# Attention scores from products of 64 rows in the two halves of TensorE, and values in five chunks of keys that span heads

## The chip, the cores and the metric

The kernel runs on one core of a Trainium2 chip. The metric is the device time of one execution in microseconds; the lower the better. Times in the text are microseconds (us) unless marked ns.

## What is computed

Two layers, each a cross-attention and a feed-forward part, over x of 2 x 2048 tokens of 512 features in float32. The context has 2 x 154 rows. Cut to what matters for the change, the two attentions are:

```python
# layer 0: x = x + xattn0(layernorm(x), ctx)       16 heads of 32
q = split_heads(norm_x @ w_q.T + b_q); k = split_heads(ctx @ w_k.T + b_k); v = split_heads(ctx @ w_v.T + b_v)
w = softmax(q @ k.T / sqrt(32)); attn = merge(w @ v) @ w_o.T + b_o
# layer 1: x = x + xattn1(layernorm(x), ctx)       16 heads of 64
q = split_heads(norm_x @ w_q); k, v = split_heads(ctx @ w_kv)
w = softmax(q @ k.T * 64 ** -0.5)
attn = normalise(relu(merge(w @ v) @ w_out1) @ w_out2) * gamma
```

So per token and head there are 154 scores, a softmax over them and a weighted sum of 154 values. Feed-forward 0 has a gated part and a retrieval over 2048 experts; feed-forward 1 is a butterfly network, folded into matrices by the kernel.

## The kernel before, in words

`build` runs six stages in sequence: `prepare`, `attention(0)`, `ffn0`, `attention(1)`, `fuse` and `ffn1`. Inside a stage each engine has its own program, ordered by semaphores that are written by hand. Tensors go from stage to stage through scratch memory in DRAM.

`prepare` projects the context once. For the keys it stores `kz`: per head a block of 128 partitions x 154 keys, in which only the head's own 32 (layer 0) or 64 (layer 1) partitions are filled, by ScalarE (line 256), and the rest are zeros from GpSimd's memsets (line 204). The values are stored with a column of ones per head, in `vm` for the first 128 keys and `vr` for the remaining 26 (`REM`). The products for those 26 rows (line 239) use 26 weight columns of the array, all the others 128.

`attention` runs over 8 blocks of 512 tokens (4 tiles of 128). In a block PE transposes the normalised input (line 657), projects the queries (line 669, or split products at line 315 in layer 0), runs the score phase of 16 units, transposes its output (line 722) and does the output projections (lines 730, 738, 315). A unit is one tile of 128 tokens and one group of 4 heads. A unit goes through these steps:

- `scores(u)` on PE: two products of 128 rows x 308 columns (two heads of 154 keys), line 685. As the keys' blocks are zero elsewhere, the weights are always all 128 partitions of `qT`. Each product writes one of the two banks of the unit's buffer; there are two such buffers.
- `shift(u)` on VectorE: the maximum of each head (line 835) and its subtraction (line 840) into `probs`.
- ScalarE: the exponential of the first 128 keys of each head in place (line 786), and that of the 26 remaining ones into `tails` (line 787).
- `turn(u)` on PE: four transposes of 128 x 128 (line 695) and one of the 104 tail columns (line 696); ScalarE copies them to `ptS` (lines 781, 782).
- `weigh(u)` on PE: one product of 104 rows over all four heads' remaining values (line 703), and four products of one head each with the first 128 keys (line 705), all added up in one bank.
- `normalise(u)` on VectorE: the reciprocal of the sums and the multiplication (lines 848, 850).

PE's loop issues `scores(u)`, `turn(u-2)`, `weigh(u-3)`, and VectorE's `shift(u)`, `normalise(u-3)`. A float32 product is two PE instructions with a weight load each in the profile, so that the two products of a unit are "x4".

SP loads the next block's keys and values in `load_kv` (lines 597 to 602): one DMA for `kz`, one for `vm`, four for `vr`. It does so once the last unit of the block has been normalised; PE waits for them ahead of the next block's first scores (line 676). Behind it on SP's queue come the store of the block's output and the next input's load.

Of the kernel before, what the change touches and what calls it, by code (L numbers as in the profile page):

```python
# [35 lines left out]
GROUPS = HEADS // GH  # L36
UNITS = TILES * GROUPS
# [93 lines left out]
def prepare(nc, a, s):  # L131

    with ExitStack() as ctx:
# [10 lines left out]
        kz = [sb(f"kz{i}", [P, BATCH, HEADS, CTX]) for i in range(2)]  # L144
        dks = (32, 64)
        vm = [sb(f"vm{i}", [P, BATCH, HEADS, dks[i] + 1]) for i in range(2)]
# [17 lines left out]
        k_steps = lambda n: sum(P // dks[q[1]] for q in jobs[:n] if q[0] == "k")  # L164
# [4 lines left out]
        with nc.Block() as block:  # L169
            @block.sync  # L170
            def _(sp):
# [29 lines left out]
            def _(pool):  # L201
                pool.memset(keyz[:, :, :], 0.0).then_inc(zeroed, 1)
                for layer in range(2):
                    pool.memset(kz[layer][:, :, :, :], 0.0).then_inc(zeroed, 1)
# [39 lines left out]
            def _(act):  # L244
                act.wait_ge(loaded, 5 * 16)
                act.wait_ge(zeroed, 7)
                for n, (kind, layer, b, i) in enumerate(jobs):
                    if kind != "k":
                        continue
                    dk = dks[layer]  # L250
                    per = P // dk
                    act.wait_ge(made, n + 1)
                    for j in range(per):
                        rows = slice(j * dk, (j + 1) * dk)
                        bias = bk0[rows, i:i + 1] if layer == 0 else 0.0
                        last = act.activation(kz[layer][rows, b, i * per + j, :], banks[n % 8][rows, 0:CTX],
                                              ACT.Identity, bias=bias)
                        last.then_inc(k_done, 1)
# [255 lines left out]
def attention(nc, a, s, layer, x_in, x_out):  # L514
# [12 lines left out]
    with ExitStack() as ctx:  # L527
# [17 lines left out]
        kz = sb("kz", [P, HEADS, CTX])  # L545
        vm = sb("vm", [P, HEADS, VW])
        vr = sb("vr", [GH * REM, GROUPS, GH, VW])
        probs = [sb(f"probs{i}", [P, GH, CTX]) for i in range(4)]
        tails = [sb(f"tails{i}", [P, GH * REM]) for i in range(4)]
# [27 lines left out]
        ps = lambda name, shape: ctx.enter_context(nc.psum_tensor(f"{pre}_{name}", shape, F32))  # L577
        score = Ring(sem, "score", [ps(f"score{i}", [P, 2, 512]) for i in range(2)], UNITS)
# [6 lines left out]
        with nc.Block() as block:  # L585
            @block.sync
            def _(sp):
# [7 lines left out]
                sp.wait_ge(z["vr_zeroed"], 1)  # L595

                def load_kv(b):
                    sp.dma_start(kz[:, :, :], s["kz"][layer][b].rearrange("a p n -> (a p) n")).then_inc(z["kv_loaded"], 16)
# [41 lines left out]
            def _(pe):  # L640
                pe.wait_ge(z["id_step"], 2)
                with pe.Fori(0, BLOCKS) as it:
# [33 lines left out]
                    pe.wait_ge(z["kv_loaded"], (it + 1) * 16 * (2 + GH))  # L676

                    def scores(u):
# [3 lines left out]
                        for half in range(2):  # L682
                            f = g * CG + half * (CG - 1)
                            h = g * GH + 2 * half
                            last = pe.matmul(score.buf(u)[:, half, 0:2 * CTX], qT[:, f, t * P:(t + 1) * P],  # L685
                                             kz[:, h:h + 2, :], start=True, stop=True)
                        last.then_inc(score.full(u), 1)

                    def turn(u):
                        pe.wait_ge(z["exp_done"], (it * UNITS + u + 1) * 2)  # L690
# [1119 lines left out]
```

## Time and profile before

| | |
|---|---|
| median of 3 runs | 4872.57 us (4870.12 to 4874.43) |
| the profiled execution: time, span | 4869.21 us, 4867.4 us |
| TensorE (PE) busy | 4470.1 us, 92% |
| TensorE weight loads (PEld) busy | 3463.4 us, 71% |
| VectorE (DVE) busy | 2455.8 us, 50% |
| ScalarE (ACT) busy | 1398.0 us, 29% |
| GpSimd (POOL) busy | 347.6 us, 7% |
| mean granted clock of TensorE | 0.963 |
| line 685, all score products | 321.1 us, 1024 instructions |

Attention 0 runs from about 94 to 830 us of the span, attention 1 from about 2918 to 4000 us. Until some 500 us GpSimd works on the butterfly's matrices beside attention 0. The profile is of one execution; each row of a timeline gives the start, the length from the first start to the last end of merged instructions, the engine, line and tiles, and in brackets the engine's idle time before it and what ended that.

### The profile page before, as it was taken

To read this page: it belongs to the slowest core of one execution; us is meant where nothing else is said; L and a number is where in the kernel's file an instruction comes from. 1 tells how busy PE (TensorE), PEld (TensorE's weight loads), DVE (VectorE), ACT (ScalarE), POOL (GpSimd) and SP (SyncE) were. 2 spreads that over 40 slices of the span, in tenths; PEclk is the share of its full clock that TensorE was granted. 3 is DMA by queue.
4 is the path that set the end of the run, shared out by engine and by line. 5 is a ranking of instruction groups with operands and counts; after the bars stand their busy time and mean duration, and the time that the engine had idled before them with its cause. 6 is when DMAs were issued, how large, how long until landed. Compare 5 with 4: busy or idle time off the path is not lost. (4 is left out here: it accounts for less than half of the span.)

```text
span 4867.4 us, 58413 instructions
## 1 busy us (share of the span) xinstructions
PE 4470.1 (92%) x20624; PEld 3463.4 (71%) x20624; DVE 2455.8 (50%) x5865; ACT 1398.0 (29%) x2620; POOL 347.6 (7%) x140
## 2 busy tenths in 40 slices
PE   6787897879999999999999998999999985999999
PEld 3676776668888888888888875555555553788887
DVE  2566565768666666666666633443333341222222
ACT  2343343314121212121212113332332222333232
POOL 2988000000000000000000000000000000000000
PEclk8898998989999999999999999999999997999999
DMA  6444112627454545455545542110111119400100
GB/s 228 179 175 164 65 52 85 244 100 270 164 200 169 196 168 199 169 191 177 191 169 186 184 149 100 42 41 26 41 41 41 41 38 362 183 26 26 52 26 34
DMA packets 162417, 631.93 MB, mean 130 GB/s; under 512 B 22372, under 2 KB 23396, under 8 KB 125900
## 3 DMA queue, kind: packets, MB, share of 16 engines
q1 hardware_dynamic: 156204, 571.07, 33.0%
q0 software_dynamic: 3744, 50.33, 2.6%
q10 hardware_dynamic: 2304, 8.39, 0.4%
q8 instruction: 96, 1.57, 0.1%
q14 instruction: 69, 0.57, 0.0%
HBM read 515.79 MB, written 113.95 MB: 129 GB/s over the span
## 5 line engine op out<-in xcount | busy, mean ns | idle before, releaser
L315 PE MATMUL ff_work<-ff_xnT_s,ff_w_s 128*128 128x512 f32 x4608 | 1102.1, 393 | 2.6 <-issue 1.9
L315 PEld LDWEIGHTS ff_work<-ff_xnT_s,ff_w_s 128*128 128x128 f32 x4608 | 873.4, 190 | 185.8 <-issue 2.8
L315 PE MATMUL ff_acc<-ff_w_s,ff_hid_s 128*128 128x512 f32 x3072 | 761.1, 397 | 0.0
L315 PEld LDWEIGHTS ff_acc<-ff_w_s,ff_hid_s 128*128 128x128 f32 x3072 | 573.0, 190 | 117.2
L1365 DVE TENSOR_TENSOR ff_hid_s<-ff_hid,ff_hid_s 128x512 fp32r<-128x512 f32 x256 | 176.8, 691 | 617.2 <-ACT ff_hid_s L1277 616.1
L835 DVE TENSOR_REDUCE at_mx<-at_score 128x4 f32<-128x616 f32 x256 | 204.2, 798 | 473.5 <-PE at_score L685 473.5
L315 PE MATMUL ff_work<-ff_room,ff_wexp 128*128 128x512 f32 x1536 | 368.3, 390 | 1.6 <-DVE ff_room L1723 1.6
L315 PE MATMUL ff_acc<-ff_wcon,ff_room 128*128 128x512 f32 x1536 | 368.6, 390 | 0.0
L685 PE MATMUL at_score<-at_kz,at_qT 128*128 128x308 f32 x1024 | 321.1, 439 | 25.7 <-ACT at_qT L762 14.7
L1733 DVE TENSOR_TENSOR ff_room<-ff_act,ff_room 128x512 fp32r<-128x512 f32 x128 | 88.7, 693 | 501.3 <-ACT ff_room L1700 501.3
L315 PEld LDWEIGHTS ff_work<-ff_room,ff_wexp 128*128 128x128 f32 x1536 | 289.6, 189 | 62.2 <-issue 2.0
L315 PEld LDWEIGHTS ff_acc<-ff_wcon,ff_room 128*128 128x128 f32 x1536 | 287.8, 188 | 59.4
L1304 ACT ACTIVATE ff_silu<-ff_work,ff_bg 128x512 f32<-128x512 f32 x128 | 88.3, 690 | 772.3 <-PE ff_work L315 772.2
L705 PEld LDWEIGHTS at_acc<-at_vm,at_ptS 128*128 128x128 f32 x2048 | 258.9, 191 | 7.8
L705 PE MATMUL at_acc<-at_vm,at_ptS 128*128 128x33 f32 (+1 forms) x2048 | 253.3, 267 | 0.0
L685 PEld LDWEIGHTS at_score<-at_kz,at_qT 128*128 128x128 f32 x1024 | 176.0, 191 | 81.0 <-issue 24.6
L669 PE MATMUL at_acc<-at_xnT,at_wq 128*128 128x512 f32 x512 | 223.5, 597 | 5.9 <-ACT at_xnT L762 5.9
L730 PE MATMUL at_acc<-at_qT,at_wo 128*128 128x512 f32 x512 | 221.6, 593 | 5.9 <-ACT at_qT L762 5.9
L1304 ACT ACTIVATE ff_silu<-ff_work 128x512 f32<-128x512 f32 x128 | 76.6, 598 | 506.7 <-PE ff_work L315 506.7
L1695 ACT ACTIVATE ff_act<-ff_work,ff_bh 128x512 f32<-128x512 f32 x128 | 88.4, 690 | 447.6 <-PE ff_work L315 447.5
L840 DVE TENSOR_TENSOR at_probs<-at_score,at_mx 128x616 f32<-128x616 f32 x256 | 204.6, 799 | 8.8
L781 ACT COPY at_ptS<-at_pt 128x512 f32<-128x512 f32 x256 | 149.6, 584 | 191.5 <-PE at_pt L696 191.2
(180 smaller groups left out, 5656.0 us busy)
## 6 DMA issues: line engine op xcount, KB each, us to landing
ff_w_s<-scratch_w1s SPq DMA_DIRECT2D x112, 1024.0 KB, 4.8
ff_w_s<-scratch_w2s SPq DMA_DIRECT2D x224, 512.0 KB, 3.5
ff_w_s<-scratch_w1s SPq DMA_DIRECT2D x112, 512.0 KB, 3.5
at_bw<-in_up_w POOLq DMA_DIRECT2D x11, 2048.0 KB, 7.5
at_bw<-in_down_w POOLq DMA_DIRECT2D x11, 2048.0 KB, 7.5
at_kz<-scratch_kz SPq DMA_DIRECT2D x16, 1232.0 KB
ff_xin<-scratch_x SPq DMA_DIRECT2D x17, 1024.0 KB, 6.5
scratch_x<-at_xres SPq DMA_DIRECT2D x16, 1024.0 KB, 4.5
```

The costliest lines, as they stand in the source:

```text
L315: last = pe.matmul(out, lhsT(x), rhs(y), start=start and k == 0, stop=stop and k == 2)
L669: last = pe.matmul(bank[:, :], wq[:, c, f * P:(f + 1) * P], xnT[:, c, :], start=c == 0, stop=c == DC - 1)
L685: last = pe.matmul(score.buf(u)[:, half, 0:2 * CTX], qT[:, f, t * P:(t + 1) * P], kz[:, h:h + 2, :], start=True, stop=True)
L705: last = pe.matmul(bank[:, j * VW:(j + 1) * VW], pT[:, j, :], vm[:, g * GH + j, :], start=False, stop=j == GH - 1)
L730: last = pe.matmul(bank[:, :], wo[:, c, f * P:(f + 1) * P], oT[:, c, :], start=c == 0, stop=c == FT - 1)
L781: act.copy(ptS[n % 2][:, 0:GH, :], pt.buf(n)[:, 0, :].rearrange("p (j k) -> p j k", j=GH)).then_inc(pt.free(n), 1)
L835: st.give(dve.tensor_reduce(m.rearrange("p (a b) -> p a b", a=2), sc.rearrange("p a (b k) -> p a b k", b=2), AX.X, ALU.max))
L840: dve.tensor_tensor(out, sc.rearrange("p a (b k) -> p a b k", b=2), top, ALU.subtract).then_inc(score.free(u), 1)
L1304: act.activation(silu[u % 2][:, :], work[at["first", u] % 4][:, :], ACT.Silu, bias=bias).then_inc(z["silu_done"], 1)
L1365: dve.tensor_tensor(hid_s[u % 4][:, 1, :], hid[u % 2][:, :], hid_s[u % 4][:, 0, :].bitcast(F32), ALU.subtract).then_inc(z["hid_ready"], 1)
L1695: act.activation(act_out[i % 2][:, :], work.buf(i)[:, :], ACT.Gelu, bias=bh[:, i:i + 1]).then_inc(work.free(i), 1)
L1733: dve.tensor_tensor(h[:, 1, :], act_out[i % 2][:, :], h[:, 0, :].bitcast(F32), ALU.subtract).then_inc(z["hid_ready"], 1)
```

## The change

Keys. `kz` becomes `[128, FT, PAIR, 154]`, with FT the number of 128-row query tiles (4 and 8) and PAIR 2 in layer 0 and 1 in layer 1. In layer 0 the two heads of each half of 64 partitions lie side by side, with zeros in the other head's 32 partitions; in layer 1 there are no zeros. A score product now takes 64 partitions of `qT` and of `kz`: in layer 0 two products of 308 columns per unit, in layer 1 four of 154 columns. The half r of the partitions writes bank r.

Values. The four heads' 154 keys are taken as one row of 616 and cut in five chunks (four of 128, one of 104), so one exponential covers all and `tails` goes. Chunk products have the values of the one or two heads that lie in the chunk, with zeros where the other head's keys are. `SEGMENTS` lists the eight pieces (chunk, place in it, head, first partition, first key, count): 128; 26 and 102; 52 and 76; 78 and 50; 104 partitions. The tile `v` is zeroed once by VectorE.

```diff
+PAIR = (2, 1)
+CHUNKS_V = -(-GH * CTX // P)
+HEADS_OF = [range(P * k // CTX, (min(P * (k + 1), GH * CTX) - 1) // CTX + 1) for k in range(CHUNKS_V)]
+SEGMENTS = [(k, j - HEADS_OF[k].start, j, max(j * CTX - k * P, 0), max(k * P - j * CTX, 0),
+             min((j + 1) * CTX, (k + 1) * P) - max(j * CTX, k * P)) for k in range(CHUNKS_V) for j in HEADS_OF[k]]
...
-        kz = [sb(f"kz{i}", [P, BATCH, HEADS, CTX]) for i in range(2)]
+        kz = [sb(f"kz{i}", [P, BATCH, HEADS * dks[i] // P, PAIR[i], CTX]) for i in range(2)]
...
-                        for name, t in (("kz", kz), ("vm", vm), ("vr", vr)):
-                            sp.dma_start(s[name][layer][b], t[layer][:, b, :, :].rearrange("p h k -> p (h k)")).then_inc(stored, 16)
+                        for to, t in ((s["v"][layer][b, 0:P, :], vm), (s["v"][layer][b, P:, :], vr)):
+                            sp.dma_start(to, t[layer][:, b, :, :].rearrange("p h k -> p (h k)")).then_inc(stored, 16)
+                        sp.dma_start(s["kz"][layer][b], kz[layer][:, b, :, :, :].rearrange("p f j k -> p (f j k)")).then_inc(stored, 16)
...
-                    for j in range(per):
-                        rows = slice(j * dk, (j + 1) * dk)
+                    for j in range(4 if layer == 0 else 1):
+                        rows = slice(j * 32, (j + 1) * 32) if layer == 0 else slice(0, P)
...
+        by_bank = (lambda p: p.rearrange("p (r q) k -> p r q k", r=2), lambda p: p.rearrange("p (q r) k -> p r q k", r=2))[layer]
...
-                    sp.dma_start(vm[:, :, :], s["vm"][layer][b].rearrange("a p n -> (a p) n")).then_inc(z["kv_loaded"], 16)
-                    src = s["vr"][layer][b].rearrange("a p (g j v) -> (a p) g j v", g=GROUPS, j=GH)
-                    for j in range(GH):
-                        sp.dma_start(vr[REM * j:REM * (j + 1), :, j, :], src[:, :, j, :]).then_inc(z["kv_loaded"], 16)
+                    src = s["v"][layer][b].rearrange("a k (g j v) -> (a k) g j v", g=GROUPS, j=GH)
+                    for k, place, j, row, key, n in SEGMENTS:
+                        sp.dma_start(v[row:row + n, :, k, place, :], src[key:key + n, :, j, :]).then_inc(z["kv_loaded"], 16)
...
-                        for half in range(2):
-                            f = g * CG + half * (CG - 1)
-                            h = g * GH + 2 * half
-                            last = pe.matmul(score.buf(u)[:, half, 0:2 * CTX], qT[:, f, t * P:(t + 1) * P],
-                                             kz[:, h:h + 2, :], start=True, stop=True)
+                        for f in range(g * CG, (g + 1) * CG):
+                            for r in range(2):
+                                rows, q = slice(64 * r, 64 * (r + 1)), f % CG
+                                last = pe.matmul(score.buf(u)[:, r, q * CTX:(q + PAIR[layer]) * CTX],
+                                                 qT[rows, f, t * P:(t + 1) * P], kz[rows, f, :, :], start=True, stop=True)
...
-                        p = probs[u % 4]
-                        for j in range(GH):
-                            pe.transpose(pt.buf(u)[:, 0, j * P:(j + 1) * P], p[:, j, 0:P], ident[:, :])
-                        pe.transpose(pt.buf(u)[0:GH * REM, 1, 0:P], tails[u % 4][:, :], ident[:, :]).then_inc(pt.full(u), 1)
+                        p = probs[u % 4][:, :, :].rearrange("p j k -> p (j k)")
+                        for k in range(CHUNKS_V):
+                            n = min(P, GH * CTX - k * P)
+                            last = pe.transpose(pt.buf(u)[0:n, k // 4, k % 4 * P:(k % 4 + 1) * P], p[:, k * P:k * P + n], ident[:, :])
+                        last.then_inc(pt.full(u), 1)
...
-                        pe.matmul(bank[:, 0:GH * VW], pT[0:GH * REM, GH, :], vr[:, g, :, :], start=True, stop=False)
-                        for j in range(GH):
-                            last = pe.matmul(bank[:, j * VW:(j + 1) * VW], pT[:, j, :], vm[:, g * GH + j, :],
-                                             start=False, stop=j == GH - 1)
+                        for k in (1, 3, 0, 2, 4):
+                            j, n, heads = HEADS_OF[k].start, min(P, GH * CTX - k * P), len(HEADS_OF[k])
+                            last = pe.matmul(bank[:, j * VW:(j + heads) * VW], pT[0:n, k, :], v[0:n, g, k, 0:heads, :],
+                                             start=k == 1, stop=k == CHUNKS_V - 1)
...
-                            act.activation(p[:, :, 0:P], p[:, :, 0:P], ACT.Exp).then_inc(z["exp_done"], 1)
-                            act.activation(tails[u % 4][:, :].rearrange("p (j k) -> p j k", j=GH), p[:, :, P:CTX],
-                                           ACT.Exp).then_inc(z["exp_done"], 1)
+                            act.activation(p[:, :, :], p[:, :, :], ACT.Exp).then_inc(z["exp_done"], 1)
...
-                        out = probs[u % 4][:, :, :].rearrange("p (a b) k -> p a b k", a=2)
+                        out = by_bank(probs[u % 4][:, :, :])
```

## Rows read from the trace of the kernel before

**Rows 1.** The page: the span, and each engine's busy time.
```profile
span 4867.4 us, 58413 instructions
PE 4470.1 (92%) x20624; PEld 3463.4 (71%) x20624; DVE 2455.8 (50%) x5865; ACT 1398.0 (29%) x2620; POOL 347.6 (7%) x140
```
**Rows 2.** Busy time by stretch, all engines, one score phase of each layer.
```profile
core 0: us, PE busy (x) PEld busy (x) DVE busy (x) ACT busy (x) POOL busy (x), PEclk, DMA share, GB/s
677.30:717.00 39.70, 38.69 (x259) 32.95 (x259) 29.65 (x55) 23.19 (x58) 0.00 (x0) 1.00 0.00 0
3229.00:3277.00 48.00, 46.77 (x304) 40.01 (x302) 34.64 (x64) 25.36 (x65) 0.00 (x0) 1.00 0.00 0
```
**Rows 3.** Timeline of one unit's round in layer 0, block 5.
```profile
622.12 1.28 PE L685 MATMUL at_score<-at_kz,at_qT 128*128 128x308 f32 x4
...
622.46 0.94 PE L685 MATMUL at_score<-at_kz,at_qT 128*128 128x308 f32 x3
...
622.40 0.63 ACT L786 ACTIVATE at_probs<-at_probs 128x512 f32<-128x512 f32 x1 [0.37 <-DVE at_probs L840]
...
622.94 0.27 ACT L787 ACTIVATE at_tails<-at_probs 128x104 f32<-128x104 f32 x1
...
623.24 0.60 PE L695 MATMUL at_pt<-at_ident,at_probs 128*128 128x128 f32 x4
623.44 0.80 DVE L835 TENSOR_REDUCE at_mx<-at_score 128x4 f32<-128x616 f32 x1 [0.61 <-PE at_score L685]
...
623.79 0.39 PE L703 MATMUL at_acc<-at_vr,at_ptS 104*128 104x132 f32 x2
...
624.01 0.98 PE L705 MATMUL at_acc<-at_vm,at_ptS 128*128 128x33 f32 x8
...
624.83 1.28 PE L685 MATMUL at_score<-at_kz,at_qT 128*128 128x308 f32 x4
...
625.25 0.29 DVE L850 TENSOR_TENSOR at_o<-at_acc,at_rz 128x128 f32<-128x128 f32 x1
```
**Rows 4.** Timeline of one unit's round in layer 1.
```profile
3242.34 1.25 PE L685 MATMUL at_score<-at_kz,at_qT 128*128 128x308 f32 x4
...
3243.43 0.60 PE L695 MATMUL at_pt<-at_ident,at_probs 128*128 128x128 f32 x4
...
3243.98 0.60 PE L703 MATMUL at_acc<-at_vr,at_ptS 104*128 104x260 f32 x2
...
3244.42 1.00 PE L705 MATMUL at_acc<-at_vm,at_ptS 128*128 128x65 f32 x8
...
3245.26 1.25 PE L685 MATMUL at_score<-at_kz,at_qT 128*128 128x308 f32 x4
```
**Rows 5.** Groups by line and form: products of 154 columns in preparation.
```profile
L232 PE MATMUL prep_ps<-prep_ctxT,prep_wkv 128*128 128x154 f32 x128 | 17.2, 294 | 0.0
```
**Rows 6.** Timeline in preparation, where 128 weight columns become 26 and back.
```profile
22.12 0.19 PEld L239 LDWEIGHTS prep_ps<-prep_wv,prep_ctxT 128*128 128x128 f32 x1 [0.24 <-issue]
22.55 1.13 PE L239 MATMUL prep_ps<-prep_wv,prep_ctxT 128*128 128x512 f32 x2
...
23.07 0.10 PEld L239 LDWEIGHTS prep_ps<-prep_wv,prep_ctxT 128*26 128x26 f32 x1 [0.76 <-issue]
...
26.10 0.59 PE L239 MATMUL prep_ps<-prep_wv,prep_ctxT 128*26 128x512 f32 x1
...
26.62 0.19 PEld L232 LDWEIGHTS prep_ps<-prep_ctxT,prep_wk 128*128 128x128 f32 x1 [0.84 <-issue]
...
26.85 0.43 PE L232 MATMUL prep_ps<-prep_ctxT,prep_wk 128*128 128x154 f32 x2
```
**Rows 7.** Timeline of SP's DMA issues for a block, and the scores that use them.
```profile
641.18 0.33 SPq L598 DMA_DIRECT2D at_kz<-scratch_kz  x1
641.70 0.33 SPq L599 DMA_DIRECT2D at_vm<-scratch_vm  x1
642.22 4.07 SPq L602 DMA_DIRECT2D at_vr<-scratch_vr  x4
...
677.40 2.34 PE L685 MATMUL at_score<-at_kz,at_qT 128*128 128x308 f32 x8 [0.96 <-ACT at_qT L762]
```

More of the change, by code:

```diff
@@ L163, in prepare @@
                 jobs += [("fold", 0, 0, c) for c in range(DC)]
-        k_steps = lambda n: sum(P // dks[q[1]] for q in jobs[:n] if q[0] == "k")
+        k_steps = lambda n: sum((4, 1)[q[1]] for q in jobs[:n] if q[0] == "k")
         v_steps = lambda n: sum(q[0] != "k" for q in jobs[:n])
@@ L203, in _ @@
                 for layer in range(2):
-                    pool.memset(kz[layer][:, :, :, :], 0.0).then_inc(zeroed, 1)
+                    pool.memset(kz[layer][:, :, :, :, :], 0.0).then_inc(zeroed, 1)
                     pool.memset(vm[layer][:, :, :, dks[layer]:], 1.0).then_inc(zeroed, 1)
@@ L249, in _ @@
                         continue
-                    dk = dks[layer]
-                    per = P // dk
                     act.wait_ge(made, n + 1)
-                    for j in range(per):
-                        rows = slice(j * dk, (j + 1) * dk)
+                    for j in range(4 if layer == 0 else 1):
+                        rows = slice(j * 32, (j + 1) * 32) if layer == 0 else slice(0, P)
                         bias = bk0[rows, i:i + 1] if layer == 0 else 0.0
-                        last = act.activation(kz[layer][rows, b, i * per + j, :], banks[n % 8][rows, 0:CTX],
-                                              ACT.Identity, bias=bias)
-                        last.then_inc(k_done, 1)
+                        act.activation(kz[layer][rows, b, i, j % 2, :], banks[n % 8][rows, 0:CTX],
+                                       ACT.Identity, bias=bias).then_inc(k_done, 1)
             @block.vector
@@ L544, in attention @@
         qT = sb("qT", [P, FT, BLOCK])
-        kz = sb("kz", [P, HEADS, CTX])
-        vm = sb("vm", [P, HEADS, VW])
-        vr = sb("vr", [GH * REM, GROUPS, GH, VW])
+        kz = sb("kz", [P, FT, PAIR[layer], CTX])
+        v = sb("v", [P, GROUPS, CHUNKS_V, 2, VW])
         probs = [sb(f"probs{i}", [P, GH, CTX]) for i in range(4)]
-        tails = [sb(f"tails{i}", [P, GH * REM]) for i in range(4)]
         ptS = [sb(f"ptS{i}", [P, GH + 1, P]) for i in range(2)]
@@ L594, in _ @@
                     sp.dma_start(wo[:, :, :], a["wo0"].rearrange("(c p) n -> p c n", p=P)).then_inc(z["wo_loaded"], 16)
-                sp.wait_ge(z["vr_zeroed"], 1)
+                sp.wait_ge(z["v_zeroed"], 1)
                 def load_kv(b):
-                    sp.dma_start(kz[:, :, :], s["kz"][layer][b].rearrange("a p n -> (a p) n")).then_inc(z["kv_loaded"], 16)
-                    sp.dma_start(vm[:, :, :], s["vm"][layer][b].rearrange("a p n -> (a p) n")).then_inc(z["kv_loaded"], 16)
-                    src = s["vr"][layer][b].rearrange("a p (g j v) -> (a p) g j v", g=GROUPS, j=GH)
-                    for j in range(GH):
-                        sp.dma_start(vr[REM * j:REM * (j + 1), :, j, :], src[:, :, j, :]).then_inc(z["kv_loaded"], 16)
+                    sp.dma_start(kz[:, :, :, :], s["kz"][layer][b].rearrange("a p n -> (a p) n")).then_inc(z["kv_loaded"], 16)
+                    src = s["v"][layer][b].rearrange("a k (g j v) -> (a k) g j v", g=GROUPS, j=GH)
+                    for k, place, j, row, key, n in SEGMENTS:
+                        sp.dma_start(v[row:row + n, :, k, place, :], src[key:key + n, :, j, :]).then_inc(z["kv_loaded"], 16)
                 load_kv(slice(0, 1))
@@ L675, in _ @@
                     made(U_PV - 1)
-                    pe.wait_ge(z["kv_loaded"], (it + 1) * 16 * (2 + GH))
+                    pe.wait_ge(z["kv_loaded"], (it + 1) * 16 * (1 + len(SEGMENTS)))
                     def scores(u):
@@ L1749, in build @@
     scratch = lambda name, shape: nc.dram_tensor("scratch_" + name, shape, F32).ap()
-    s = {"kz": [scratch(f"kz{i}", (BATCH, P, HEADS * CTX)) for i in range(2)],
-         "vm": [scratch(f"vm{i}", (BATCH, P, HEADS * (dk + 1))) for i, dk in enumerate((32, 64))],
-         "vr": [scratch(f"vr{i}", (BATCH, REM, HEADS * (dk + 1))) for i, dk in enumerate((32, 64))],
+    s = {"kz": [scratch(f"kz{i}", (BATCH, P, HEADS * dk // P * PAIR[i] * CTX)) for i, dk in enumerate((32, 64))],
+         "v": [scratch(f"v{i}", (BATCH, CTX, HEADS * (dk + 1))) for i, dk in enumerate((32, 64))],
          "fold": scratch("fold", (P, 2 * DC * D)),
```

4 lines of the change are left out of this document (2 added, 2 removed).

## The prediction

> **What bounds the kernel now.** I read the page's engine shares first, then the score phases by stretch, then the timeline of one unit in each layer, and last the preparation stage, the one place before the change where TensorE alters the part of its array that an instruction uses. TensorE (PE) is busy 92% of the span [rows 1]. In the phases that the change touches it is busy 38.7 of 39.7 us (layer 0) and 46.8 of 48.0 us (layer 1) at a granted clock of 1.00, while VectorE has 29.7 and 34.6 us and ScalarE 23.2 and 25.4 us [rows 2]. So PE's own sequence sets the end there. There are 16 such phases (8 blocks in each of two layers) of 16 units each, 256 units.
>
> The timeline of one unit in layer 0 shows PE going round every 2.71 us (622.12 to 624.83): four score instructions 1.12 us (two products; a float32 product is two instructions), five transposes 0.55 us, the remainder rows' product 0.22 us, and the four products of 33 columns 0.82 us, eight instructions at 0.10 us each [rows 3]. VectorE's work for a unit, from the maximum at 623.44 to the end of the multiply at 625.54, is 2.10 us, and it waits 0.61 us for the scores. So there are 0.6 us to gain before VectorE takes over. In layer 1 the round is 2.92 us: scores 1.09, transposes 0.55, the remainder product (260 columns) 0.44, the four of 65 columns 0.84 [rows 4].
>
> **What the change does to the scores.** The first score instruction takes 0.34 us and the other three 0.26 us each [rows 3]. That is the rate of 308 columns streamed twice at 2.4 GHz, plus 0.08 us for the first weight load, which nothing hides because the 33-column products ahead are themselves paced by their loads. Afterwards each product uses 64 rows of the array. Layer 0 keeps two products of 308 columns, one in each half. Layer 1 gets four products of 154 columns.
>
> How much may run together is not in this trace, for no product of it uses half the rows; the bounds are none (1.12 us) and all (0.34 + 0.26 = 0.60 us). I take a value between. The order is A-high, A-low, B-high, B-low. If instructions start in order, A-low has to wait for A-high (same half), and B-high, queued behind it, can only run beside A-low; B-low then runs alone. That makes three slots in place of four: 0.34 + 0.26 + 0.26 = 0.86 us, a saving of 0.26 us per unit.
>
> The Trainium skill (TensorE: Matmul & The Clock Gate, Part 3) says that products in different row groups start some nanoseconds apart, but that matmuls start and end strictly in program order; by its first half alone the score stage would be 0.60 us, by both halves it is 0.86 us. No row here shows either.
>
> In layer 1 there are eight instructions of 154 columns. Alone they take 17.2/128 = 0.134 us each [rows 5]. Staggered as above they need five slots, 0.67 us. But each has a weight load, and loads followed each other at 0.10 us in the 33-column stretch [rows 3]; eight of them and the last stream take 8 x 0.103 + 0.13 = 0.95 us. Loads, not streams, would set the pace. Saving: 0.14 us (bounds: 0.03 us slower with no overlap, 0.49 us faster if the loads of the two halves overlap too).
>
> **The cost of changing the array's shape.** In preparation PE goes from products with 128 weight columns to products with 26. Instructions there follow at 0.43 us. The last wide one starts at 22.55 and has streamed by 22.98; the next load starts only at 23.07, though loads normally run one instruction ahead (22.12 belongs to the one starting at 22.55). The way back is the same: 26.10 + 0.43 = 26.53, load at 26.62, and the second instruction at 26.85 puts the first at 26.72 [rows 6]. So a change of shape lets PE run empty: 0.09 us until the load, and 0.19 us until columns flow where the load of 128 columns is exposed. A load of 104 columns (among the transposes) and one of 104 rows (the remainder product) show no such gap, the sequence 623.24 to 624.01 runs on at 0.11 us an instruction [rows 3]. I take the same price for a change between 128 and 64 rows, with bounds nothing and 0.5 us for a pair. Each unit gets a pair of them. Going in, the score load now waits for the last small product to stream (0.03 us in layer 0, 0.05 in layer 1) and for the 0.09 us; its exposure is paid already. Coming out, the transposes' load is no longer hidden: 0.19 us. A pair costs 0.31 us in layer 0 and 0.33 us in layer 1.
>
> The Trainium skill (TensorEngine Tiling (Array Packing), Key Properties) states that a change of the tiling mode drains TensorE, while changing only the tile does not. The trace agrees for columns [rows 6]; for rows no run here shows it yet. By the rule each unit pays a pair, without it nothing, and that is the rival named third below.
>
> **Weighted values.** The five chunk products replace one remainder product and four head products. The columns add to the same (264 and 520), the instructions too (ten). In layer 0 all are paced by their loads: 1.04 us before, ten at 0.10 after, no change. In layer 1, 0.44 + 0.84 = 1.28 us become ten of at most 130 columns at the 0.11 us that the 128-column transposes show [rows 4]: 1.10 us, a saving of 0.18 us (bounds 0 and 0.25).
>
> **ScalarE and VectorE.** One exponential over 616 columns replaces two, which ran from 622.40 to 623.21, 0.81 us [rows 3]. From 0.63 us for 512 and 0.27 for 104 columns, 616 take 0.72 us. ScalarE isn't the bound, so the 0.09 us count only once a phase, at its end: 16 x 0.09 = 1.4 us. VectorE's operations keep their sizes; only the order in which layer 1 writes heads changes. I take nothing for it.
>
> **Loads on SP.** load_kv issues 9 DMAs in place of 6 (keys, and eight segments of values in runs of 132 or 260 bytes). Now the six take 641.18 to 646.29, the four strided ones 4.07 us, and the first score of the next block comes at 677.40 [rows 7]. Eight segments cost 8.1 us by the piece, or 24 us if the price goes with the number of runs (2464 against 416). Both are under the 36 us that stand free; the output store queued behind them on SP is at worst a few microseconds late, and only the load of the next input follows from it. Keys shrink to half. In preparation the memsets and half of layer 1's key copies go away, beside PE's products. I take 1 us for its shorter last store. Cost of the loads: 0, if their cover goes, what exceeds 36 us times 14.
>
> **The sum.** All 16 units of a phase save on their scores; the first two score stages run back to back and the last ones have none beside them, so 14 pairs of changes remain. Layer 0: 8 x (14 x 0.31 - 16 x 0.26) = +1.4 us. Layer 1: 8 x (14 x 0.33 - 16 x (0.14 + 0.18)) = -4.0 us. Phase ends -1.4, preparation -1. Sum -5 us. The profiled execution has a span of 4867.4 us and took 4869.2 us; the median of the three runs is 4872.6 us, 3.4 us above it. Against the median the forecast is 4867 us. Its own spread comes from the pair's price, known to some 0.1 us, times 224: 4845 to 4890.
>
> **The rivals.**
> 1. The halves overlap in full, with the changes of shape. Layer 0 then saves 0.52 us per unit: 8 x (4.34 - 8.32) = -32 us; with layer 1 as above -38 us, 4834 us; -83 us if loads overlap too. For it: the two products use different banks. Against it: the order of the queue, above.
> 2. Slower: no overlap, with the changes. Layer 0: 8 x 14 x 0.31 = +35 us; layer 1: 8 x (14 x 0.33 + 16 x (0.03 - 0.18)) = +18 us; with the rest +50 us, 4922 us. It decides as soon as overlap gives less than some 0.27 us per unit of layer 0. For it: four loads and streams per product pair still pass one queue, and every small product in this trace is paced by its loads.
> 3. A change of rows drains nothing. Then the savings stand alone: 128 x 0.26 + 128 x 0.32 = 74 us and the ends: 4795 us; with full overlap 4762 us (a unit of 2.19 us is still above VectorE's 2.10), with none about 4848 us. For it: 104 rows or columns pass without a gap. Against it: both lie above half of the array; 26 columns, below it, do show the gap [rows 6].
> 4. The nine loads come late, and each block waits. It needs more than 36 us; 0.02.
>
> **How the numbers follow.** Forecast 0.47, full overlap 0.16, no overlap 0.15, no drain 0.20, loads 0.02. This kernel can be told from no change at about 0.2%, 10 us. Of the forecast's 0.47, 0.16 lies over 10 us faster, 0.18 within, 0.13 slower. Faster: 0.16 + 0.16 + 0.20 = 0.52; same 0.18; slower 0.13 + 0.15 + 0.02 = 0.30. The range leaves out full overlap without drain and the far ends of the pair's price: 4785 to 4925 us.
>
> **What would show it.** In the timeline of a unit: the first weight load of the scores 0.09 us or more after the last small product has streamed, and a gap before the first transpose; the third score instruction starting beside the second (stagger), beside the first (full), or 0.26 us after it (none). The round should be 2.76 us in layer 0 and 2.93 in layer 1. The values' products of layer 1 should take 1.10 us. A wait of PE for the key and value loads would be the fourth rival. What would make me wrong most likely is the pair's price, which I carry over from columns to rows.

## The result and the profile after

The changed kernel takes 4788.61 us (median of 4 runs, 4784.56 to 4795.34), the kernel before 4871.34 us (4 runs, 4864.58 to 4874.43). The ratio is 0.9833, with a 95% interval of 0.9816 to 0.985: 83 us faster. That lies inside the predicted range, near its low end, and 78 us below the forecast of 4867 us. The direction was right and the size was not. What happened is the far end of the first rival: the two halves overlap in full, their weight loads too, and the changes of shape are paid (-83 us). The lines below are picked from the views; those between them are left out.

The profiled execution took 4790.82 us, its span is 4789.0 us and its mean granted clock 0.961 (before: 4869.21, 4867.4 and 0.963). From the page of the changed kernel, the rows that answer to [rows 1], and of section 5 the scores, the values, the exponential and the maximum:

```profile
span 4789.0 us, 59229 instructions
PE 4375.6 (91%) x21136; PEld 3380.3 (71%) x21136; DVE 2473.8 (52%) x5865; ACT 1370.6 (29%) x2348; POOL 343.4 (7%) x140
...
L841 DVE TENSOR_REDUCE at_mx<-at_score 128x4 f32<-128x616 f32 x256 | 204.3, 798 | 401.8 <-PE at_score L691 392.9
...
L713 PE MATMUL at_acc<-at_v,at_ptS 128*128 128x66 f32 (+5 forms) x2560 | 309.4, 269 | 0.0
...
L691 PE MATMUL at_score<-at_kz,at_qT 64*128 64x154 f32 (+1 forms) x1536 | 200.3, 368 | 34.3 <-DVE at_probs L846 19.3
...
L794 ACT ACTIVATE at_probs<-at_probs 128x616 f32<-128x616 f32 x256 | 183.6, 717 | 84.3 <-DVE at_probs L846 82.6
```

PE is busy 94.5 us less, and its score products take 200.3 us instead of 321.1, with 1536 instructions instead of 1024. VectorE still waits for PE's scores ahead of its maxima (392.9 us in all), so PE's sequence still sets the pace inside a phase. Only the first three distances between maxima are VectorE's own, 1.54 us each before and after. One exponential takes 717 ns, against the 0.72 us foretold.

Layer 0, one unit's round. Row by row it answers to [rows 3]; the first fence is the timeline, and the second has rows of the same stretch from narrower windows, in which fewer instructions are merged:

```profile
602.35 0.30 PEld L691 LDWEIGHTS at_score<-at_kz,at_qT 64*128 64x128 f32 x4
602.36 0.79 PE L691 MATMUL at_score<-at_kz,at_qT 64*128 64x308 f32 x4
603.07 0.52 PEld L702 LDWEIGHTS at_pt<-at_ident,at_probs 128*128 128x128 f32 x5 [0.42 <-issue]
603.08 0.77 PE L702 MATMUL at_pt<-at_ident,at_probs 128*128 128x128 f32 x5
603.19 0.80 DVE L841 TENSOR_REDUCE at_mx<-at_score 128x4 f32<-128x616 f32 x1 [0.22 <-PE at_score L691]
603.68 1.20 PE L713 MATMUL at_acc<-at_v,at_ptS 128*128 128x66 f32 x10
604.81 0.79 PE L691 MATMUL at_score<-at_kz,at_qT 64*128 64x308 f32 x4
```

```profile
602.12 0.19 PEld L713 LDWEIGHTS at_acc<-at_v,at_ptS 104*128 104x128 f32 x1
602.35 0.19 PEld L691 LDWEIGHTS at_score<-at_kz,at_qT 64*128 64x128 f32 x2
602.36 0.53 PE L691 MATMUL at_score<-at_kz,at_qT 64*128 64x308 f32 x2
602.46 0.19 PEld L691 LDWEIGHTS at_score<-at_kz,at_qT 64*128 64x128 f32 x2
602.72 0.43 PE L691 MATMUL at_score<-at_kz,at_qT 64*128 64x308 f32 x2
```

The rows show the two products' instructions in pairs: two loads from 602.35, two from 602.46, two streams from 602.36 and two from 602.72. Two slots of 0.26 us then follow each other where before there were four, and with the first load in front the scores are through at 602.72 + 0.26 = 602.98, 0.63 us after their first load. The shape changes show too. The last load before the scores is at 602.12. With 0.11 us for the load and twice 33 columns at 2.4 GHz its instruction has streamed by about 602.26 (an estimate), and the scores' load comes only at 602.35: 0.09 us. The transposes' load comes at 603.07, again 0.09 us after the last column. The round is 2.45 us (602.36 to 604.81), before 2.71.

Layer 1 of the changed kernel, timeline, answering to [rows 4]:

```profile
3197.74 0.56 PEld L691 LDWEIGHTS at_score<-at_kz,at_qT 64*128 64x128 f32 x8
3197.74 0.80 PE L691 MATMUL at_score<-at_kz,at_qT 64*128 64x154 f32 x8
3198.46 0.77 PE L702 MATMUL at_pt<-at_ident,at_probs 128*128 128x128 f32 x5
3199.07 1.23 PE L713 MATMUL at_acc<-at_v,at_ptS 128*128 128x130 f32 x10
3200.22 0.80 PE L691 MATMUL at_score<-at_kz,at_qT 64*128 64x154 f32 x8
```

Eight loads are over within 0.56 us, where eight in a row at the old 0.10 us would take more than 0.8. The stage is 0.72 us (3197.74 to 3198.46), before 1.09. It is 0.11 us of first load, four slots of 0.134 and 0.09 of shape change, 0.73 in sum. The values take 1.15 us instead of 1.28. The round is 2.48 us, before 2.92.

Where the span's 78.4 us went, from the starts of the maxima in both traces. The first maximum comes 3.4 us earlier (142.60 to 139.22); the first input load of attention 0 is 2.5 us earlier, where the forecast had 1, but `order_aabb` and `paired_middle`, which have the same preparation, show only 1.0 and 1.3. The eight score phases of layer 0, first maximum to last, shrink from 299.9 to 274.8 us in sum (-25.1), those of layer 1 by 5.4 us each (40.0 to 34.6; -43.6 in sum). The seven stretches between phases of layer 1 lose 9.2 us in sum (mostly 92.9 to 91.7 each), with the same 23.9 us at the lower clock. Those of layer 0 grow by 5.5 us (355.6 to 361.1). The rest, -2.6 us, lies between the layers and behind.

What grows in layer 0 are the first three stretches (177.7 to 185.4 us), those in which GpSimd works beside; the last four shrink by 2.3 us. In the first three PE waits 44.3 us for VectorE's sum of the output and the residual (line 878), before 37.8 (line 872). That sum frees PE's banks, and it stands behind two of VectorE's operations that are slow there. One of them is the addition of the output's bias. Its rows in the first stretch before, in the first stretch after, and in the fifth stretch after, where GpSimd is done:

```profile
L865 DVE TENSOR_TENSOR at_xres<-at_xres,at_bo 128x512 f32<-128x512 f32 x4 | 11.5, 2930 | 0.0
L871 DVE TENSOR_TENSOR at_xres<-at_xres,at_bo 128x512 f32<-128x512 f32 x4 | 15.5, 3932 | 0.0
L871 DVE TENSOR_TENSOR at_xres<-at_xres,at_bo 128x512 f32<-128x512 f32 x4 | 2.5, 684 | 0.0
```

The instruction is the same, and takes 2.93, 3.93 and 0.68 us. So most of what came back between these phases is a wait for VectorE where GpSimd runs at the same time. No run isolates GpSimd's part. The lower clock has a share too: 78.5 us of the three stretches against 68.3.

The loads, from the SP timeline and PE's first scores of the next block, answering to [rows 7]:

```profile
627.16 0.33 SPq L605 DMA_DIRECT2D at_kz<-scratch_kz  x1
627.71 7.72 SPq L608 DMA_DIRECT2D at_v<-scratch_v  x8
645.03 0.37 SPq L636 DMA_DIRECT2D scratch_x<-at_xres  x1
663.58 1.31 PE L691 MATMUL at_score<-at_kz,at_qT 64*128 64x308 f32 x8 [0.96 <-ACT at_qT L770]
```

Eight pieces are issued in 7.72 us; nothing waits for them. The first scores waited for ScalarE's copy of the queries, as before, and in all 16 blocks this wait is about as long as before (0.96 us in layer 0, 0.87 in layer 1).

### The profile page after: what moved, and what is told of

Read it like the earlier page. It is cut to its first block and busy times, and to the rows that moved or that the text cites. A ratio compares the mean times of both kernels' runs of the same rounds, so it can differ in the third digit from the quotient of the medians.

```text
span 4789.0 us, 59229 instructions
## 1 busy us (share of the span) xinstructions
PE 4375.6 (91%) x21136; PEld 3380.3 (71%) x21136; DVE 2473.8 (52%) x5865; ACT 1370.6 (29%) x2348; POOL 343.4 (7%) x140
## 5 line engine op out<-in xcount | busy, mean ns | idle before, releaser
L841 DVE TENSOR_REDUCE at_mx<-at_score 128x4 f32<-128x616 f32 x256 | 204.3, 798 | 401.8 <-PE at_score L691 392.9
L713 PE MATMUL at_acc<-at_v,at_ptS 128*128 128x66 f32 (+5 forms) x2560 | 309.4, 269 | 0.0
L713 PEld LDWEIGHTS at_acc<-at_v,at_ptS 128*128 128x128 f32 (+1 forms) x2560 | 304.8, 191 | 0.0
L691 PE MATMUL at_score<-at_kz,at_qT 64*128 64x154 f32 (+1 forms) x1536 | 200.3, 368 | 34.3 <-DVE at_probs L846 19.3
L794 ACT ACTIVATE at_probs<-at_probs 128x616 f32<-128x616 f32 x256 | 183.6, 717 | 84.3 <-DVE at_probs L846 82.6
L702 PE MATMUL at_pt<-at_ident,at_probs 128*128 128x128 f32 (+1 forms) x1280 | 196.2, 284 | 8.4 <-ACT at_ptS L790 8.4
```

The source lines that it names most:

```text
L691: last = pe.matmul(score.buf(u)[:, r, q * CTX:(q + PAIR[layer]) * CTX], qT[rows, f, t * P:(t + 1) * P], kz[rows, f, :, :], start=True, sto ...
L702: last = pe.transpose(pt.buf(u)[0:n, k // 4, k % 4 * P:(k % 4 + 1) * P], p[:, k * P:k * P + n], ident[:, :])
L713: last = pe.matmul(bank[:, j * VW:(j + heads) * VW], pT[0:n, k, :], v[0:n, g, k, 0:heads, :], start=k == 1, stop=k == CHUNKS_V - 1)
L794: act.activation(p[:, :, :], p[:, :, :], ACT.Exp).then_inc(z["exp_done"], 1)
L841: st.give(dve.tensor_reduce(m.rearrange("p (a b) -> p a b", a=2), sc.rearrange("p a (b k) -> p a b k", b=2), AX.X, ALU.max))
```

## The experiments

Each ratio is to the kernel before, run in the same batch. Differences between two changed kernels that were run in different batches are taken from the medians and are good to a few us. The cuts of code show the lines that matter. Rounds below are distances between maxima at full clock, median of a layer; phases run from the first to the last maximum. Before they are 2.705 us and 37.5 us in layer 0, 2.918 and 40.0 in layer 1; in the changed kernel 2.453 and 34.2, 2.487 and 34.6.

**Each half of the change alone.** `scores_only` is the changed kernel with the values as before:

```diff
-for k in (1, 3, 0, 2, 4): ... pe.matmul(bank[...], pT[0:n, k, :], v[0:n, g, k, 0:heads, :], ...)
+pe.matmul(bank[:, 0:GH * VW], pT[0:GH * REM, GH, :], vr[:, g, :, :], start=True, stop=False)
+for j in range(GH): ... pe.matmul(bank[:, j * VW:(j + 1) * VW], pT[:, j, :], vm[:, g * GH + j, :], ...)
```

> The scores as products of 64 rows alone; values, tails and the two exponentials as in the kernel before. Theory: the halves run at the same time, weight loads too, and each unit pays one pair of shape changes (0.31 us). Then the score stage alone saves 0.52 - 0.31 = 0.2 to 0.26 us per unit in layer 0 and 0.25 in layer 1: 4806 to 4818 us. Rival (the stagger of the prediction, and a gain that comes from the values and the exponential): about 4865 us.

Measured: 4830.24 us, ratio 0.9914 (0.9897 to 0.993). Rounds 2.457 and 2.703. That is 12 us above the expected band. The saving per round is there (0.25 and 0.215 us), but the stretches between the phases take 10.7 us more than before, 5.1 in layer 0 and 5.6 in layer 1, where 44.4 us in place of 23.9 are at the lower clock.

`values_only` is the changed kernel with the keys' layout and the scores as before:

```diff
-for f in range(g * CG, (g + 1) * CG): for r in range(2): pe.matmul(..., qT[rows, f, ...], kz[rows, f, :, :])
+for half in range(2): pe.matmul(score.buf(u)[:, half, 0:2 * CTX], qT[:, f, ...], kz[:, h:h + 2, :])
```

> The five chunks and the single exponential alone; keys with their zeros and the products of 128 rows as in the kernel before. Theory: layer 1 saves 0.18 us per unit, layer 0 nothing, the ends of phases 1.4 us: 4845 to 4850 us. Rival (the chunks carry most of the gain): under 4830 us.

Measured: 4838.08 us, ratio 0.9937 (0.992 to 0.9954). Rounds 2.702 and 2.702. This is 7 us less than the expected band: the layer 1 round gains 0.216 us, not 0.18. Its timeline in layer 1:

```profile
3229.97 1.26 PE L695 MATMUL at_score<-at_kz,at_qT 128*128 128x308 f32 x4
3231.06 0.71 PE L706 MATMUL at_pt<-at_ident,at_probs 128*128 128x128 f32 x5
3231.61 1.23 PE L717 MATMUL at_acc<-at_v,at_ptS 128*128 128x130 f32 x10
3232.67 1.25 PE L695 MATMUL at_score<-at_kz,at_qT 128*128 128x308 f32 x4
```

In layer 0 the round's whole gain is the scores' (2.705 to 2.457), and the values give nothing. In layer 1 the scores give 0.215 and the values 0.216 us a unit, both together 0.431: the parts add up. In the medians they give 41 and 33 us, the whole change 83. With the scores undone the values' stage is 1.06 us (3231.61 to 3232.67); with them it is 1.15, since the scores' load then waits for the last product.

**Is it the halves?** `same_half` sends every score product to the lower rows, so the scores of the heads in the upper half are computed from the wrong rows; sizes, counts and banks stay:

```diff
-qT[rows, f, t * P:(t + 1) * P], kz[rows, f, :, :], start=True
+qT[0:64, f, t * P:(t + 1) * P], kz[0:64, f, :, :], start=True
```

> The changed kernel, but the second product of each pair also reads rows 0 to 63 (the scores of heads in the upper half are then computed from the wrong rows). Work, loads, sizes and shape changes stay; only the two halves can't run at once. Full overlap in the changed kernel: layer 0 loses 0.52 us per unit, layer 1 0.5 us, 130 us in all, 4915 to 4930 us. Stagger in the changed kernel: half of that, 4840 to 4855 us. No overlap there: 4789 us.

Measured: 5201.49 us, ratio 1.0662 (1.0626 to 1.0697). That is far above the expected 4915 to 4930 us. Layer 1's round is 3.004 us, 0.52 us longer: the overlap is gone. Layer 0 doesn't measure that, because its clock is not the same. Windows of this kernel, a score phase of layer 0 and a stretch of layer 1 (columns as in [rows 2]), and two maxima of layer 0 that follow each other:

```profile
147.00:222.00 75.00, 75.00 (x268) 59.78 (x267) 27.43 (x54) 18.86 (x42) 66.42 (x27) 0.50 0.31 126
3000.00:3900.00 900.00, 843.80 (x3905) 590.27 (x3904) 375.53 (x718) 242.49 (x455) 0.50 (x2) 0.97 0.24 76
```

```profile
561.05 0.80 DVE L841 TENSOR_REDUCE at_mx<-at_score 128x4 f32<-128x616 f32 x1 [1.84 <-PE at_score L691]
566.63 0.80 DVE L841 TENSOR_REDUCE at_mx<-at_score 128x4 f32<-128x616 f32 x1 [1.84 <-PE at_score L691]
```

The granted clock is 0.50, that is 1.2 GHz, in 70.6 to 73.0 us of every score phase of layer 0 (73.6 to 74.7 us long), and in this window of 75 us PE is busy throughout. The round is 5.58 us. The same stage of the changed kernel runs at 1.00:

```profile
150.00:182.00 32.00, 30.50 (x243) 25.58 (x242) 23.78 (x51) 18.23 (x39) 30.41 (x12) 1.00 0.37 141
```

The two kernels differ only in which rows the second product uses, and each ran at another level of the clock; why is open. To have the price of the overlap without that, `same_half_l1` does it in layer 1 alone:

```diff
-rows, q = slice(64 * r, 64 * (r + 1)), f % CG
+rows, q = slice(64 * r, 64 * (r + 1)) if not layer else slice(0, 64), f % CG
```

> As same_half, in layer 1 only (there both products of a pair read rows 0 to 63, so its scores are computed from the wrong rows); layer 0 is the changed kernel's. In same_half layer 0's phases ran at half of TensorE's clock and layer 1's at the full one, so this takes the clock out of the comparison. Theory (the halves' overlap is worth 0.52 us per unit of layer 1): 8 x 16 x 0.5 = 66 us more than the changed kernel, 4850 to 4860 us, layer 0's phases as in the changed kernel (34.2 us each). Rival (the missing overlap draws the clock down here too once layer 0 is fast): 4900 us or more.

Measured: 4855.29 us (10 runs), ratio 0.9973 (0.9964 to 0.9983). The expected 4850 to 4860 us came in. Layer 0 is as in the changed kernel (2.453 us). Layer 1's timeline:

```profile
3231.96 1.08 PEld L691 LDWEIGHTS at_score<-at_kz,at_qT 64*128 64x128 f32 x8
3231.96 1.31 PE L691 MATMUL at_score<-at_kz,at_qT 64*128 64x154 f32 x8
3233.20 0.76 PE L702 MATMUL at_pt<-at_ident,at_probs 128*128 128x128 f32 x5
3234.96 1.31 PE L691 MATMUL at_score<-at_kz,at_qT 64*128 64x154 f32 x8
```

The stage is 1.24 us (3231.96 to 3233.20) in place of 0.72, and its eight loads stretch over 1.08 us in place of 0.56. Eight slots have become four, 4 x 0.134 = 0.54; measured is 0.517 a round (3.004 less 2.487). The kernel is 66.7 us slower than the changed one. That this equals 128 x 0.517 = 66 us is in part chance. In the traces the phases of layer 1 are only 54.6 us longer in sum, because the first rounds of a phase hardly change; 3.2 us of that come from 6.8 us at the lower clock in one phase. The stretches between them are 9.5 us longer, with 37.5 us at the lower clock in place of 23.9. Without the side-by-side run the half-row products would have made layer 1's scores slower than before (1.24 against 1.09 us), and its round too (3.004 against 2.918 us), although the saving of the values is in it.

**Does the order of issue matter?** My forecast let a waiting product hold back the one behind it. `order_aabb` makes that worst: in layer 1 both products of the lower half (four instructions), then both of the upper.

```diff
-for f in range(g * CG, (g + 1) * CG):
-    for r in range(2):
+for r in range(2):
+    for f in range(g * CG, (g + 1) * CG):
```

> The changed kernel with layer 1's four score products issued lower, lower, upper, upper in place of lower, upper, lower, upper. Layer 0 is untouched. If instructions start strictly in program order, four slots of 0.13 us become seven: 0.4 us per unit of layer 1, 4835 to 4845 us. If an instruction for a free half may pass one that waits for the other half: 4789 us, no change.

Measured: 4798.32 us, ratio 0.9851 (0.9835 to 0.9868). Layer 1's timeline:

```profile
3205.85 0.80 PE L691 MATMUL at_score<-at_kz,at_qT 64*128 64x154 f32 x8
3206.58 0.77 PE L702 MATMUL at_pt<-at_ident,at_probs 128*128 128x128 f32 x5
3207.18 1.23 PE L713 MATMUL at_acc<-at_v,at_ptS 128*128 128x130 f32 x10
3208.34 0.80 PE L691 MATMUL at_score<-at_kz,at_qT 64*128 64x154 f32 x8
```

The stage is 0.73 us and the round 2.493 us, against 2.487 with the halves alternating. Strict order would have let only the fourth and fifth instruction meet: seven slots of 0.134 us, 0.4 us more. So a product for a free half isn't held up by those that wait for the other, at least over four instructions. The instructions of a pair start 13 ns apart in this trace and 7 ns apart with the halves alternating, which fits the changed order. The strict order's 4835 to 4845 us did not come. The kernel's 10 us over the changed one (in the medians, with overlapping intervals of the ratio) are not in the rounds; in the trace two of the stretches between phases of layer 1 have 10.2 us at the lower clock where the others have 3.4.

The Trainium skill (TensorE: Matmul & The Clock Gate, Part 3) says that products in different row groups start nanoseconds apart, and that matmuls start and end strictly in program order. The pairs of instructions agree with the first half. For the second half the trace differs: with four instructions of one half ahead, the stage kept its 0.73 us. The measurement decides.

**What does a change of shape cost?** `two_visits` splits a unit's scores in layer 1 into two visits, one before the transposes and one after them, and so adds a pair of shape changes per unit and nothing else:

```diff
-scores(u)
+scores(u, (0,))
 turn(u - 2)
+if layer: scores(u, (1,))
 weigh(u - 3)
```

> The changed kernel; in layer 1 the unit's scores are issued in two visits, the first pair of products ahead of the transposes as now, the second pair behind them. Same instructions, pairs still side by side; one more pair of shape changes per unit. Theory (a pair costs about 0.3 us): 14 x 8 pairs, 30 to 42 us more, 4820 to 4832 us. Rival (changes of rows are free): 4789 us.

Measured: 4867.53 us (10 runs), ratio 0.9998 (0.9988 to 1.0008); 4820 to 4832 us were expected. Its round in layer 1 is 2.881 us at full clock:

```profile
3211.84 0.53 PE L691 MATMUL at_score<-at_kz,at_qT 64*128 64x154 f32 x4
3212.30 1.33 PE L714 MATMUL at_acc<-at_v,at_ptS 128*128 128x130 f32 x10
3213.56 0.53 PE L691 MATMUL at_score<-at_kz,at_qT 64*128 64x154 f32 x4
3214.03 0.77 PE L703 MATMUL at_pt<-at_ident,at_probs 128*128 128x128 f32 x5
3214.72 0.53 PE L691 MATMUL at_score<-at_kz,at_qT 64*128 64x154 f32 x4
```

The control, `before_two_visits`, splits the kernel before in the same way. There all products have 128 rows, so the split adds no change of shape:

```diff
-scores(u)
+scores(u, (0,) if layer else (0, 1))
 turn(u - 2)
+if layer: scores(u, (1,))
 weigh(u - 3)
```

> Control for the two visits: the kernel before with the same split of layer 1's scores, where all products use 128 rows and the shape never changes. Theory: 4871 us, within 5 us. Rival (the split itself costs, by what the first weight load and VectorE's later start cost): 4885 us or more.

Measured: 4881.27 us (10 runs), ratio 1.0028 (1.0019 to 1.0038). That is 12.6 us above the kernel before in the same batch, more than the 5 us expected. Its round is 2.921 us, 0.003 over the kernel before; in the trace (+9.1 us) it is 1.1 us a phase at the phases' starts.

An extra pair costs 0.394 us per unit (2.881 less 2.487), the split by itself 0.003. The pair's parts in the timelines: the two visits take 0.46 and 0.47 us against 0.72 in one (+0.21), the transposes 0.69 against 0.61 and the values 1.26 against 1.15. The forecast's 0.33 was for a pair whose entry exposes no new load; here the second visit exposes one, 0.08, and 0.41 is what the same working gives. This kernel is 79 us slower than the changed one, and the price times 128 is 50 us of that. In the traces the rest is with the lower clock: four of its phases hold stretches of it (43.1 to 44.6 us in place of 40.5), and the stretches between phases of layer 1 are 11.4 us longer (47.8 us at the lower clock in place of 23.9).

The pair that the changed kernel pays is cheaper. In layer 0 two of four slots of 0.26 us are gone, and the round is only 0.252 us shorter: 0.27 us for the pair. In layer 1 `same_half_l1` and `values_only` both run without overlap, and differ by the pair and by eight instructions of 0.134 us in place of four of 0.26: 3.004 less 2.702 less 0.03, again 0.27 us. Both are estimates from these rows.

**Fewer changes.** If a pair costs that much, half the pairs should be a gain. `paired` issues the scores of two units together:

```diff
-for u in range(UNITS + 3):
-    scores(u); turn(u - 2); weigh(u - 3)
+for u in range(0, UNITS + 4, 2):
+    scores(u); scores(u + 1)
+    for w in (u, u + 1): turn(w - 2); weigh(w - 3)
```

> The changed kernel with two units' scores issued back to back, then both units' transposes and values. Half of the shape changes go: 7 x 16 pairs less. Theory: 0.31 us each, up to 35 us less, 4754 us; VectorE's lumps may give back up to half: 4754 to 4775 us. Rival (VectorE becomes the bound because it waits for the pair): 4789 us or more.

Measured: 4828.88 us, ratio 0.9925 (0.9909 to 0.9942); 40 us slower than the changed kernel, where 4754 to 4775 us were expected. Two units of its layer 0:

```profile
760.09 1.39 PE L691 MATMUL at_score<-at_kz,at_qT 64*128 64x308 f32 x8
...
763.24 0.18 DVE L856 RECIPROCAL at_rz<-at_acc 128x4 f32<-128x4 f32 x1 [0.66 <-PE at_acc L713]
...
764.75 1.13 PE L691 MATMUL at_score<-at_kz,at_qT 64*128 64x308 f32 x6
```

Two units take 4.66 us, 2.33 each in place of 2.453, so in the middle of a phase the pair saved is a gain. The phases nonetheless take 34.1 us where they are clean (3 of the 8 of layer 0), 37.3 where they hold 6.8 us at the lower clock (4 of the 8) and 38.4 in one with 10.2, and in layer 1 35.2 and 37.9: the starts and ends lose what the middle gains. Inside a pair VectorE waits 0.66 us for the values of the unit that it normalises next. `paired_lag4` moves that back by one unit:

```diff
-for u in range(UNITS + 3): shift(u); normalise(u - 3)
+for u in range(UNITS + 4): shift(u); normalise(u - 4)
```

> As paired, and VectorE normalises a unit one step later (four units behind in place of three), so that it doesn't wait for the second values' product between two shifts. Theory: 5 to 15 us better than paired where VectorE waits for values there, near 4754 us. Rival: the same as paired.

Measured: 4833.48 us, ratio 0.9929 (0.9913 to 0.9946), mean granted clock 0.946. The expected gain of 5 to 15 us over `paired` is not there: all but one of the phases now hold 6.8 us or more at the lower clock, and layer 1's take 36.1 us. `paired_middle` pairs only units 3 to 14, so that starts and ends stay as in the changed kernel:

```diff
+for us in [(0,), (1,), (2,)] + [(u, u + 1) for u in range(3, 15, 2)] + [(15,), (16,), (17,), (18,)]:
```

> The changed kernel with six pairs of units in the middle of a phase (units 3 to 14) whose scores are issued back to back; the first three units and the last ones are issued as in the changed kernel. In a middle stretch of paired at the full clock a pair of units took 4.67 us in layer 0 (760.08 to 764.75), 2.335 per unit against 2.453. Theory (half the shape changes save that, and the lumps at the ends of a phase and the clock were what took it back in paired): 12 x 0.12 x 16 = 23 us less than the changed kernel, 4766 us; 4780 us if layer 1 gains nothing. Rival (back-to-back scores leave TensorE waiting inside the phase and its clock falls again): 4789 us or more.

Measured: 4791.82 us (4 runs, 4778.18 to 4799.53), ratio 0.9833 (0.9815 to 0.9852), the same as the changed kernel; 4766 us were expected. In the trace the phases are shorter, 33.0 in place of 34.2 us and 34.2 in place of 34.6, 13.6 us in all. But the stretches between them are longer: in layer 0 366.8 us in place of 361.1, in layer 1 93.2 to 94.5 each in place of 91.7 (the first is unchanged). In layer 1 and in the last four stretches of layer 0 that goes with more time at the lower clock (88.6 us in sum in place of 47.7). In the first three of layer 0 PE waits 50.4 us for VectorE's sum (line 878) in place of 44.3. The same 730 us of attention 0, first of the changed kernel, then of this one:

```profile
100.00:830.00 730.00, 579.01 (x3505) 460.67 (x3506) 467.40 (x771) 279.07 (x519) 334.18 (x121) 0.89 0.34 125
```

```profile
100.00:830.00 730.00, 570.34 (x3521) 459.70 (x3522) 459.18 (x776) 276.36 (x521) 334.62 (x121) 0.89 0.35 128
```

PE is busy 8.7 us less in it, and the granted clock is no higher. Mean clock over the whole kernel: 0.956 against 0.961. The profiled execution is the slowest of the four; the fastest, 4778.18 us, has a mean clock of 0.962. In this trace the gain is given back in the stages that follow a phase. What sets how long the lower clock lasts there stays open.

## Why the prediction came out as it did

- **What bounds the kernel**: right. PE's sequence sets the pace before and after, and VectorE's 2.10 us is still below the 2.45 us round (it waits 0.22 us for the scores).
- **The step that failed**: "If instructions start in order, A-low has to wait for A-high (same half), and B-high, queued behind it, can only run beside A-low", and with it the three slots of 0.86 us. The trace shows pairs of instructions, two slots and 0.63 us, and `order_aabb` shows that the order of issue hardly matters. That is 0.23 us a unit in layer 0. The round was foretold as 2.76 us and is 2.453; most of the other 0.08 us is the pair of shape changes and rounding.
- **A second step that failed, of the same kind**: "Loads, not streams, would set the pace" in layer 1. The eight loads were added up as if one path carried them; side by side they are over in 0.56 us, in one half they stretch over 1.08. The stage is 0.63 us and a change of shape, not 0.95 and one. Together the two steps are 128 x 0.23 + 128 x 0.32 = 70 us, most of the 78 that the forecast missed. The cheaper pair and the values would add some 16 us to that; the 5.5 us that came back between the phases of layer 0 and the first rounds of a phase stand against them.
- **The price of a shape change**: the mechanism right, although carried over from columns to rows, the size a little high. It is 0.09 us from the last column to the next load on both sides; the pair costs 0.27 us where 0.31 and 0.33 were foretold, and 0.39 us when it also exposes a load of its own. It is paid each unit, so the third rival, a change that drains nothing, falls. The Trainium skill (TensorEngine Tiling (Array Packing), Key Properties) has the rule that a change of tiling mode drains TensorE; for rows the trace now agrees, with these 0.09 us.
- **The values**: 0.18 us a unit foretold for layer 1, 0.216 measured with the scores unchanged; none in layer 0, as foretold.
- **Exponential, loads, preparation**: 0.72 us as foretold; the pieces 7.72 us for 8.1 by the piece, hidden, so the fourth rival falls; preparation -2.5 us for -1 in the one trace, -1.0 to -2.5 over the kernels that share it.
- **The rivals**: slower with no overlap was priced for all units at +53 us beside the phase ends and preparation. `same_half_l1`, which is that case in layer 1 alone, shows what the overlap is worth: 0.517 us a round. Full overlap had 0.16, with the different banks for it and the order of the queue against it. The argument against rested on nothing in the trace, and I took the value between the two ends because it was between.
- **The sum by the measured rounds**: 16 x 8 x (0.252 + 0.431) = 87 us less; 5.5 us came back between layer 0's phases, mostly where VectorE works beside GpSimd. The forecast had no term for that.
- **Luck**: the result lies in the range because the range took in the rivals, not because the forecast's step held. That the rival's far end, -83 us, meets the measured 83 us to the us is chance as well: it has the pair too dear and leaves out what came back between the phases, and the two cancel.

## What to carry to other kernels

Two products whose weights use different 64-row halves of TensorE, and that write different banks, run fully side by side here, loads included, in either order of issue tried (whether the banks have to differ was not tested). So two products with 64 or fewer useful rows each were worth putting in the two halves, in layer 1 even with twice the instructions. Each change between 128-row and 64-row instructions costs 0.09 us and whatever weight load it exposes, 0.27 to 0.39 us for a pair, so put half-row products together, and measure whether the phase's ends and the clock give it back. Where neither bound of a cost is shown by a row, let each end carry a chance, and don't take the middle as the likeliest.

## What the runs showed of the hardware that I had not expected

- Loads for the two halves overlap: eight in 0.56 us, against 1.08 us in one half.
- A product passes the three instructions ahead of it that wait for the other half (stage 0.73 us with either order).
- With all score products of layer 0 in one half, the granted clock was 0.50 for 71 to 73 us of each phase of some 74, with PE busy 75.00 us of a window of 75. The same in layer 1 (products of 154 columns) kept the full clock in all but 6.8 us of its phases. Why the one and not the other is open.
- Shorter score phases were followed by longer stretches at the lower clock (`paired_middle`: 13.6 us gained in the phases, nothing in the median time).
- One and the same VectorE addition of 128x512 took 0.68 us where GpSimd was idle and 2.93 or 3.93 us beside its work.
